# Products in f32 in place of three f16 products, and the scores of two heads at a time on the two halves of the array's rows

### What does this kernel compute?

```python
def _mha(q, k, v):                      # 16 heads of 16 columns
    scores = jnp.einsum('bhqd,bhkd->bhqk', qh, kh) / math.sqrt(hd)
    scores = jnp.where(causal[None, None], scores, MASKED_BIAS)
    attn = jax.nn.softmax(scores, axis=-1)
    return jnp.einsum('bhqk,bhkd->bhqd', attn, vh) ...
...
def _moe(x_flat, Wr, Wg, Wu, Wd):
    logits = x_flat @ Wr.T
    top_logits, top_idx = jax.lax.top_k(logits, TOP_K)
    ...
    hg = jnp.einsum('eih,th->eti', Wg, x_flat)
    hu = jnp.einsum('eih,th->eti', Wu, x_flat)
    y = jnp.einsum('ehi,eti->eth', Wd, jax.nn.silu(hg) * hu)
...
def _L1_ffn_ref(x, gate_w, w1, w2, w3, ws1, ws2, ws3):
    scores = jax.nn.sigmoid(xf @ gate_w.T)
    ...                                  # two of 8 experts, hidden 128, and one shared expert
...
x = x + _L0_xattn_ref(_layernorm(x), ctx_2048, ctx_2048)
x = x + _L0_ffn_ref(_layernorm(x), L0_ffn_Wq, ..., L0_ffn_Wd)   # self-attention, then _moe
x = x + _L1_xattn_ref(4, 256, 256, w, u, _layernorm(x), ctx_2048) # the wkv scan
x = x + _L1_ffn_ref(_layernorm(x), L1_ffn_gate_w, ..., L1_ffn_ws3)
```

### What was edited?

The weights are loaded as f32 straight to where they are used, with no staging buffer and no split on GpSimd, which now only scales the query, key and value weights. The split products become plain f32 products; where activations were split (ScalarE writes the high half, VectorE the low one) one engine now copies them once. Only the queries and keys keep their two f16 halves, which lie stacked in the 64 rows of a head. Their scores come two heads at a time: one head reads rows 0 to 63 of the array, the other rows 64 to 127, and each has a bank of its own; the ring must then have room for both banks before the first matmul. The 23 register loads of the experts' offsets, which stood ahead of the first block, are now made one block ahead each. Some turned activations move from the ring `turn_b` to `act_b`.

```diff
-            def load_unit(u):
-                kind, c, n = UNITS[u]
-                if u >= STAGES:
-                    sp.wait_ge(w_ready, u - STAGES + 1)
-                c += FIRST_COL[kind]
-                sp.dma_start(stage[u % STAGES][:, 0:n], w_d[:, c:c + n]).then_inc(staged[u % STAGES], 16)
...
-            for u in range(A_UNITS):
-                load_unit(u)
+            sp.dma_start(wa[:], w_d[:, 0:A_COLS]).then_inc(a_loaded, 16)
...
+            def load_experts(n):
+                nonlocal part
+                for _ in range(n):
+                    sp.dma_start(we[:, part * E0:(part + 1) * E0], w_d[:, A_COLS + part * E0:A_COLS + (part + 1) * E0]).then_inc(e_loaded, 16)
+                    part += 1
...
+                if k < B_PARTS:
+                    n = B_COLS // B_PARTS
+                    sp.dma_start(wb[:, k * n:(k + 1) * n], w_d[:, B_FIRST + k * n:B_FIRST + (k + 1) * n]).then_inc(b_loaded, 16)
...
-            def split(u):
-                kind, c, n = UNITS[u]
-                high, low = (w[:, c:c + n] for w in w_at[kind])
-                s = stage[u % STAGES][:, 0:n]
-                pool.wait_ge(staged[u % STAGES], 16 * (u // STAGES + 1))
-                step(pool.tensor_scalar(high, s, W_UP, 0.0, ALU.mult, ALU.add))
-                step(pool.tensor_scalar(s, s, W_UP, 0.0, ALU.mult, ALU.add))
-                wait_step()
-                pool.tensor_tensor(low, s, high, ALU.subtract).then_inc(w_ready, 1)
...
+            pool.wait_ge(a_loaded, 16)
+            for c in range(DC):
+                ins = pool.tensor_scalar(wa[:, c * 3 * DIM:(c + 1) * 3 * DIM], wa[:, c * 3 * DIM:(c + 1) * 3 * DIM], col(COL_LN1 + c), 0.0, ALU.mult, ALU.add)
+            ins.then_inc(a_ready, 1)
...
-                for u in todo[:2]:
-                    split(u)
...
-            def high(name, scale, dst, chunks=False):
+            def high(name, dst):
                 act.wait_ge(turn_filled.sem, turn_filled.at(name))
-                if not chunks:
-                    act.activation(dst, turn_b(name)[:].rearrange("p (c n) -> p c n", c=DC), ACT.Copy, scale=scale).then_inc(highs.sem, 1)
-                    return
-                for c in range(DC):
-                    ins = act.activation(dst[:, c, :], turn_b(name)[:, c * TOK:(c + 1) * TOK], ACT.Copy, scale=wln[:, c:c + 1])
-                ins.then_inc(highs.sem, 1)
+                act.activation(dst, turn_b(name)[:].rearrange("p (c n) -> p c n", c=DC), ACT.Copy, scale=QK_UP).then_inc(highs.sem, 1)
+
+            def turned(name, dst):
+                act.wait_ge(act_filled.sem, act_filled.at(name))
+                act.activation(dst, act_b(name)[:].rearrange("p (c n) -> p c n", c=DC), ACT.Copy).then_inc(act_used.sem, 1)
...
             def score_max(n, h, k):
                 name = f"s{n}.{6 * h + k}"
-                t, h0, nh = (0, 4 * k, 4) if k < 2 else (1, 2 * (k - 2), 2)
+                t, hp0, nh = (0, 0, 4) if k < 2 else (1, k // 2 * 2 - 2, 2)
                 dve.wait_ge(dve_filled.sem, dve_filled.at(name))
-                dve.tensor_reduce(nmx[h][:, t, h0:h0 + nh], dve_b(name)[:].rearrange("p (h n) -> p h n", h=nh), X, ALU.max,
+                dve.tensor_reduce(nmx[h][:, t, 2 * hp0 + k % 2:2 * (hp0 + nh):2], dve_b(name)[:].rearrange("p (h n) -> p h n", h=nh), X, ALU.max,
                                   negate=True).then_inc(dve_used.sem, 1)
...
-                elif p is not None:
-                    low(f"x{p}", None, x1T[:, 1], x1T[:, 0], chunks=True)
-                if w is not None:
-                    low(f"hT{w}", A_UP, x0T[:, 1], x0T[:, 0])
...
-            def hidden_low(k):
-                dve.wait_ge(hid_high.sem, hid_high.at(k))
-                dve.tensor_tensor(hM[k % 2][:, 1, :], turn_b(f"H{k}")[:], hM[k % 2][:, 0, :], ALU.subtract).then_inc(turn_used.sem, 1)
+                dve.tensor_tensor(sgM[k % 2], dve_b(f"U{k}")[:], sgM[k % 2], ALU.mult).then_inc(dve_used.sem, 1)
+
+            def turned_hidden(k):
+                dve.wait_ge(turn_filled.sem, turn_filled.at(f"H{k}"))
+                if k >= 2:
+                    dve.wait_ge(act_filled.sem, act_filled.at(f"Y{k - 2}"))
+                dve.tensor_copy(hM[k % 2], turn_b(f"H{k}")[:]).then_inc(turn_used.sem, 1)
...
-            def hidden_halves(b, t, c):
-                e0, n = CHUNKS1[c]
-                name = f"m{b}{t}{c}"
-                m16 = backs[b].m16
-                dve.wait_ge(back_highs.sem, back_highs.at(name))
-                dve.tensor_tensor(m16[:, t, 1, e0:e0 + n, :], turn_b(name)[:, 0:n * P].rearrange("p (e n) -> p e n", e=n),
-                                  m16[:, t, 0, e0:e0 + n, :], ALU.subtract).then_inc(turn_used.sem, 1)
...
-            def split_product(out, terms, low_low=False):
-                mm = [(l, r) for lhs, rhs in terms for l, r in ([(lhs[0], rhs[0]), (lhs[0], rhs[1]), (lhs[1], rhs[0])] + [(lhs[1], rhs[1])] * low_low)]
-                for i, (l, r) in enumerate(mm):
-                    ins = pe.matmul(out, l, r, start=(i == 0), stop=(i == len(mm) - 1))
+            def product(out, terms):
+                for i, (l, r) in enumerate(terms):
+                    ins = pe.matmul(out, l, r, start=(i == 0), stop=(i == len(terms) - 1))
                 return ins
...
             def scores(n, h, k):
-                name = f"s{n}.{6 * h + k}"
-                room(dve_b, name)
-                t, h0, nh, keys = (0, 4 * k, 4, P) if k < 2 else (1, 2 * (k - 2), 2, TOK)
+
+                names = [f"s{n}.{6 * h + k + ab}" for ab in range(2)]
+                room(dve_b, names[1])
+                t, hp0, nh, keys = (0, 0, 4, P) if k < 2 else (1, k - 2, 2, TOK)
                 if k == 0:
                     pe.wait_ge(stacked[h].sem, stacked[h].at(n))
                 qbd_, kst_ = qbd[n % 2][h], kst[n % 2][h]
-                bank = dve_b(name)[:].rearrange("p (h n) -> p h n", h=nh)
+                banks = [dve_b(name)[:].rearrange("p (h n) -> p h n", h=nh) for name in names]
                 for i in range(nh):
-                    hp, ab = divmod(h0 + i, 2)
-                    pe.matmul(bank[:, i, :], qbd_[:, hp, ab, t * P:(t + 1) * P], kst_[:, hp, 0:keys], start=(i == 0), stop=False, skip_group_check=True)
-                pe.matmul(bank[:, :, keys - P:keys], mask_id[:], mask_q[:].unsqueeze(1).broadcast_to([P, nh, P]), start=False,
-                          stop=True, skip_group_check=True).then_inc(dve_filled.sem, 1)
+                    for ab in range(2):
+                        r = slice(64 * ab, 64 * ab + 64)
+                        pe.matmul(banks[ab][:, i, :], qbd_[r, hp0 + i, ab, t * P:(t + 1) * P], kst_[r, hp0 + i, 0:keys], start=(i == 0), stop=False, skip_group_check=True)
+                for ab in range(2):
+                    pe.matmul(banks[ab][:, :, keys - P:keys], mask_id[:], mask_q[:].unsqueeze(1).broadcast_to([P, nh, P]), start=False,
+                              stop=True, skip_group_check=True).then_inc(dve_filled.sem, 1)
 
...
                     pe.wait_ge(turn_used.sem, turn_used.at(f"n{m}{h}"))
-                for i in range(3):
-                    name = f"p{m}.{3 * g + i}"
-                    room(act_b, name)
-                    q0 = 0 if i < 2 else P
-                    h0 = 4 * (g % 2) + (2 * i if i < 2 else 0)
-                    heads = range(h0, h0 + (2 if i < 2 else 4))
+
+                names = [f"p{m}.{3 * g + i}" for i in range(3)]
+                h0 = 4 * (g % 2)
+                room(act_b, names[1])
+                for hp in range(2):
+                    for ab in range(2):
+                        r = slice(64 * ab, 64 * ab + 64)
+                        pe.matmul(act_b(names[ab])[:, hp * TOK:(hp + 1) * TOK], kst_[r, h0 // 2 + hp, 0:P], qbd_[r, h0 // 2 + hp, ab, :], start=(hp == 0), stop=False,
+                                  skip_group_check=True)
+                for i, name in enumerate(names):
+                    heads = range(h0 + i, h0 + 4, 2) if i < 2 else range(h0, h0 + 4)
                     bank = act_b(name)[:].rearrange("p (h n) -> p h n", h=len(heads))
-                    for hp in range(heads[0] // 2, heads[-1] // 2 + 1):
-                        r = 2 * hp - heads[0]
-                        pe.matmul(bank[:, r:r + 2, :], kst_[:, hp, q0:q0 + P], qbd_[:, hp, :, q0:TOK], start=(r == 0), stop=False, skip_group_check=True)
+                    if i == 2:
+                        room(act_b, name)
+                        for hp in range(2):
+                            pe.matmul(bank[:, 2 * hp:2 * hp + 2, :], kst_[:, h0 // 2 + hp, P:TOK], qbd_[:, h0 // 2 + hp, :, P:TOK], start=(hp == 0), stop=False,
+                                      skip_group_check=True)
                     for r, head in enumerate(heads):
...
                 for i, name in enumerate((f"pq{p}", f"pk{p}")):
                     room(turn_b, name)
                     for o in range(DC):
```

(96 more changed lines are left out.)

298 lines of the change are left out of this document (100 added, 198 removed).

### What did one profiled run look like?

The page is one execution under the profiler, slowest core; times in us unless marked ns, Lnnn a source line. Parts: engine busy times, 40 slices in busy tenths (PEclk is TensorE's granted clock), DMA queues, the critical chain, the costliest instruction groups (busy, mean ns, idle before and its releaser), DMA issues.

```text
span 554.1 us, 9140 instructions
## 1 busy us (share of the span) xinstructions
PE 381.2 (69%) x3252; PEld 263.4 (48%) x3252; DVE 350.1 (63%) x886; ACT 197.2 (36%) x397; POOL 236.5 (43%) x215
## 2 busy tenths in 40 slices
PE   1465988969997886104999999920066585585687
PEld 1344656756675665102666666620023452453555
DVE  5986678757676653864333333307869779769753
ACT  4013434434455354300333333310026245245252
POOL 4959869497765232254697221037042040010000
PEclk9979899999999898656999999975569789798799
DMA  6686473664633000510343122011001000000000
GB/s 225 208 262 226 140 234 127 212 192 152 211 108 120 2 21 20 171 39 17 97 144 100 56 63 60 31 57 55 21 1 38 0 20 1 1 20 1 1 20 20
DMA packets 39675, 48.40 MB, mean 87 GB/s; under 512 B 3056, under 2 KB 31600, under 8 KB 39632
## 3 DMA queue, kind: packets, MB, share of 16 engines
q1 hardware_dynamic: 37760, 42.70, 24.2%
q0 software_dynamic: 1872, 5.11, 3.5%
HBM read 34.31 MB, written 13.50 MB: 86 GB/s over the span
## 4 chain that ended last, share of the span: by engine, by line
PE 40%; DVE 31%; POOL 11%; DMA 6%; issue 5%; ACT 4%; SPq 1%; DVEq 0%; POOLq 0%
POOL we L549 4%; PE dve_b L1432 3%; DMA stage<-in_weights 3%; DVE we L1352 3%; DVE we L1300 3%; DVE nmx L949 2%; PE act_b L1432 2%; POOL we L546 2%; POOL stage L547 2%; DVE work L931 2%; DMA stack_rows<-misc 2%; PE turn_b L1707 2%; PE act_b L1718 2%; PE act_b L1720 2%; PE act_b L1719 2%
## 5 line engine op out<-in xcount | busy, mean ns | idle before, releaser
L949 DVE TENSOR_REDUCE nmx<-dve_b 128x2 bf16<-128x512 f32 (+1 forms) x96 | 59.9, 679 | 4.8 <-PE dve_b L1462 4.5
L1461 PE MATMUL dve_b<-region 128*128 128x128 f16 (+1 forms) x256 | 41.1, 270 | 25.9 <-DVE nmx L949 14.8
L707 ACT ACTIVATE probs<-act_b 128x512 f32<-128x512 f32 x96 | 50.5, 604 | 22.9 <-PE act_b L1491 22.9
L652 POOL TENSOR_TENSOR krstd<-kvar,const 128x2 f32<-128x2 f32 x8 | 5.6, 705 | 117.9 <-DVE kvar L1313 103.3
L549 POOL TENSOR_TENSOR we<-stage,we 128x1024 f16<-128x1024 f32 x24 | 51.0, 2127 | 2.0
L629 POOL DMA_INDIRECT vcols<-token_rows,index x23 | 23.4, 1017 | 53.7 <-PE turn_b L1684 30.2
L1218 DVE TENSOR_TENSOR probs<-turn_b,probs 128x512 f16<-128x512 f32 x23 | 15.9, 691 | 36.0 <-ACT probs L813 36.0
L1461 PEld LDWEIGHTS dve_b<-region 128*128 128x128 f16 x256 | 21.0, 104 | 36.8 <-DVE nmx L949 20.4
L1487 PE MATMUL act_b<-region 128*128 128x256 f16 (+1 forms) x128 | 37.6, 334 | 0.4 <-ACT probs L707 0.4
L1489 PE MATMUL act_b<-nmR,pick 128*128 128x256 bf16 (+1 forms) x256 | 37.8, 250 | 0.0
L546 POOL TENSOR_SCALAR we<-stage 128x1024 f16<-128x1024 f32 x24 | 26.0, 1081 | 22.6 <-DMA stage<-in_weights 22.6
(11 more groups left out here) (245 smaller groups left out, 1119.3 us busy)
## 6 DMA issues: line engine op xcount, KB each, us to landing
stage<-in_weights SPq DMA_DIRECT2D x24, 512.0 KB, 5.0
stage<-in_weights SPq DMA_DIRECT2D x11, 384.0 KB, 3.6
stack_rows<-misc SPq DMA_DIRECT2D x8, 512.0 KB, 3.2
stack_rows<-misc SPq DMA_DIRECT2D x16, 256.0 KB, 3.7
region<-stack_rows SPq DMA_DIRECT2D x16, 256.0 KB, 2.8
region<-stack_rows SPq DMA_DIRECT2D x32, 128.0 KB, 3.2
expert_rows<-probs SPq DMA_DIRECT2D x23, 128.0 KB, 1.9
xres<-in_x SPq DMA_DIRECT2D x4, 256.0 KB, 7.4
```

The costliest lines, as they stand in the source:

```text
L707: act.activation(probs[:, k % 6, :], act_b(name)[:], ACT.Exp, scale=SCORE_DOWN).then_inc(act_used.sem, 1)
L949: dve.tensor_reduce(nmx[h][:, t, h0:h0 + nh], dve_b(name)[:].rearrange("p (h n) -> p h n", h=nh), X, ALU.max, negate=True).then_inc(dve_us ...
L1461: pe.matmul(bank[:, i, :], qbd_[:, hp, ab, t * P:(t + 1) * P], kst_[:, hp, 0:keys], start=(i == 0), stop=False, skip_group_check=True)
```

### How fast was the old version?

| what | value |
|---|---|
| median of 3 executions | 554.22 us (553.28 to 556.2) |
| the profiled execution, its own time | 555.89 us |
| its span | 554.1 us |
| PE busy | 381.2 us (69%), 3252 matmuls |
| DVE busy | 350.1 us (63%) |
| ACT busy | 197.2 us (36%) |
| POOL busy | 236.5 us (43%) |
| mean granted TensorE clock | 0.877 |
| chain that ended last | PE 40%, DVE 31%, POOL 11%, DMA 6%, issue 5%, ACT 4% |

### What did the forecast say?

The prediction took TensorE to bound the blocks and be busiest in the slots, with GpSimd's splits behind it, and VectorE to lead the last stage. 554 + 30 (blocks) - 20 (start and slots) - 6 (gap) = 558 us, between 538 and 574.

### Faster or slower?

Slower: a run takes 4.2% more time than it did.

The changed kernel takes 577.74 us (median of 4 executions, 576.47 to 579.75) against 554.56 us before (median of 4 as well): ratio 1.042, interval 1.0376 to 1.0463. It is slower by 23 us, where 558 us within 538 to 574 had been forecast.

A forecast was written before the change was run, and what follows sets the result against it.

The forecast's parts named there:

- The first experts: In the 23 blocks, f32 products need four passes in place of three: 1.3 us more per block, +30 us, all on the path.
- The pairs of heads: In the slots, two heads side by side halve the filling of twenty banks: 2.2 us less per slot, 17 in eight.
- The relief of GpSimd and VectorE: In the start and the slots' waits, no split on GpSimd and fewer half copies were estimated to give -10 us.
- the gap before the blocks: Between routing and the first block, the 23 register loads and a weight split leave: about -6 us.
- 7 off again for f32 products: In the slots, f32 products give back about 1.7 us in each of four slots: +7 us.
- The last stage: VectorE sheds 3 to 4 us per batch, TensorE gains about 6, partly behind the scan and in the tail: zero in sum.
- the forecast of +4 us: For the whole kernel, the terms +30, -20 and -6 us on 554 us, giving 558 us.

### Why was the prediction wrong?

The forecast was 558 us, within 538 to 574; the kernel took 577.7. The main cause of the slowdown is in two parts, each shown by a run. The f32 products alone, with the scores as before, take 563.3 us, about 9 more than the kernel before (interval 3 to 13). Adding the scores of two heads at a time raises that to 577.7, 14 more, and put alone into the kernel before they cost 20 us (574.3). Below, the slots are the time from the first to the last transposes of attention outputs.

- **The first experts: right.** Forecast was four passes for three, 1.3 us more per block and +30 us. Measured: 5.82 us for a block against 4.56, and +28.5 us for the stretch. With three passes put back there alone, the kernel took 554.3 us.
- **The pairs of heads: the step that failed.** The forecast halved twenty banks of 0.22 us per slot and took the 17 us off the path. Two things were wrong with it. First, the size: a group of four matmuls of 256 columns went from 0.44 to 0.33 us, not to 0.22, and the whole-row matmul ahead of it became 0.1 us longer too. A change between whole and half rows costs TensorE about 0.1 us each way, and of the ten groups in a slot all but those behind a wait pay for two. With the pairs on whole rows in the same order a slot took 22.9 us against 22.5, so side by side is worth 0.4 us a slot where the forecast had 2.2. Second, and larger, the path: the scores for the maxima go through three banks that VectorE empties at 0.69 us each. One at a time, TensorE filled three and then three. Pairs make it two, four, four, two, and the second pair of a four waits for VectorE; TensorE, which works in order, stands still meanwhile (start, length, idle time before in brackets, in the changed kernel):

```profile
103.82 0.39 PE L1330 MATMUL dve_b<-region 64*128 64x256 f16 x4
104.15 0.39 PE L1332 MATMUL dve_b<-mask_q,mask_id 128*128 128x256 bf16 x2
105.22 0.39 PE L1330 MATMUL dve_b<-region 64*128 64x256 f16 x4 [0.68 <-DVE nmx L857]
```

That wait for maxima, between 60 and 210 us, is 11.8 us in twelve places in the changed kernel. With the f32 products alone the score matmuls have none there (their weight loads do, 0.5 us); in the kernel before they have 5.9 us in three places, and with the pairs put into it 20.1. From the start to the end of the slots it is 17.4 us in 17 places in the changed kernel and 1.7 in one with the f32 products alone, 15.7 more, where the two profiled spans differ by 12.5. Half rows are not what costs: with whole rows but two banks at a time the kernel took 579.7 us and TensorE waited 10.8. With pairs only in the exponents (ScalarE's banks) the kernel took 563.9 us, with pairs only in the scores 577.9: the whole cost is in the ring between TensorE and VectorE.

- **The relief of GpSimd and VectorE: right in kind, put too low.** I gave it 10 us in the start and the slots and 6 in the gap before the blocks, and took 7 off again for f32 products: 3 us less in start and slots together. With the f32 products alone they shrank from 212.6 to 198.6 us, 14 less although those f32 products are in it. So the sum was 11 us too cautious; how that divides between the relief and the price of the products no run shows. The stretch from the last outputs to the first gate matmul shrank by 13.8 us, not 6. Of it 9.8 lie between the starts of the last ranking matmuls and of the first transposes of gathered rows (19.0 us before, 9.2 after). In the kernel before the 23 register loads fill most of that, on TensorE's own queue ("PEldq"):

```profile
L1725 PEldq TENSOR_LOAD <-offset x23: 294/301/492, 239.5 to 254.2; - x23
```

They start 0.67 us apart, and the transposes follow at 254.94. GpSimd's last weight split in the gap ended at 249.2 and so held nothing. In the changed kernel the transposes wait for the gathered rows instead. The other 4 us lie in the routing ahead of that gap, where the splitting of the rows is gone; that this is the reason was not tested.

- **The last stage: the sum of zero was right for the batches and missed the tail.** The 132.6 us from the first to the last reciprocal became 132.7. But behind the last one VectorE has no scan left that its relief could shorten, and TensorE's extra pass stands alone on the path: +7.3 us. With three passes there, the tail fell by 6.6 us, to 33.6 against 32.9 before, and the batches by 4.8.

Together, against the forecast of +4 us: the pairs +14 instead of -17, f32 with all its reliefs +9 instead of +21. The two errors were of opposite sign, and the first was the larger, 31 us against 12.

What stays open is how the cost of the pairs divides between the order of the banks and their joint claim. With other work put between the pairs the kernel took 573.5 us: in the first slot all was won back (16.8 us, against 17.2 with the f32 products alone and 21.2 in the changed kernel), in the slots with query, key and value products the delay went over to VectorE, which idled up to 5.9 us for a pair that now came late. With half rows and one bank at a time TensorE's wait was gone, but the changes between half and whole rows, twice as many, took more than that: 589.5 us. Whole rows with each bank claimed by itself, in the order of the pairs, would tell the two apart and were not tried, nor was a schedule of pairs that avoids both costs. Nor is all of the 20 us that the pairs cost in the kernel before a wait: the wait for maxima grew by 14 us, and TensorE's busy time in the slots by 4 at a mean granted clock of 0.93 against 0.98.

### What carries over to other kernels?

Before running two tiles at a time through a ring of PSUM banks, check how claims of two fit the number of banks and how long the consumer holds one: a shorter fill wins nothing if the in-order engine then stands at the claim. Price a change of precision stage by stage, in passes, and look at the tail apart, because relief on another engine may have nothing to cancel there. Before splitting the array, count the changes between half and whole rows: where each half-row group stands between whole-row matmuls, two changes of 0.1 us ate the 0.22 us that a group saved. Where two changes come in one diff, build each alone: here both parts were misjudged, and the total hid how far.

### What did the runs show of the hardware?

Half-row matmuls with different rows do run side by side: in the changed kernel the two matmuls of a pair start 3 ns apart (111.049 and 111.052 us). But a change of mode is not free. Four of 256 columns take 0.33 us between whole-row neighbours, and two of one half alone take 0.32 us too, where 0.22 would be the columns' time. The last whole-row matmul ahead takes 0.1 us more as well. The weight loads show the same: the first of a half-row group and the one behind the group each come after 0.21 us of idle time and start with their matmul (118.84), where with whole rows the load started 0.11 us ahead of it (121.77 and 121.88). In the weight-load rows of the changed kernel:

```profile
118.51 0.12 PEld L1355 LDWEIGHTS act_b<-region 64*128 64x128 f16 x4 [0.21 <-ACT probs L646]
118.84 0.11 PEld L1366 LDWEIGHTS act_b<-nmR,pick 128*128 128x128 bf16 x2 [0.21 <-issue]
```

The Trainium skill says in TensorEngine Tiling (Array Packing), section Key Properties, that changing the tiling mode drains the engine; the trace agrees, at about 0.1 us each way. Under PSUM Bottleneck the same page of the Trainium skill warns that tiling speeds TensorE up but not the emptying of the banks, which is what VectorE's 0.69 us a bank did here.

Loading a register from SBUF on TensorE's queue took 0.67 us from one load to the next, 23 of them in a row ahead of the first block (239.5 to 254.2 us). Moved one block ahead each, they left no idle time in the rows of a block.
